# Attention with a Fourier layer on eight cores: DFT products moved behind the layer norm, and the exponentials allowed four blocks ahead instead of two

### Which function is being tuned?

```python
xn = _layernorm(x)                       # x: (8, 4096, 1024) f32
# attention, 16 heads of 64
q, k, v = (xn @ W.T + b for W, b in ...) # reshaped to heads
attn = softmax(einsum('bhqd,bhkd->bhqk', q, k) / 8)
a = einsum('bhqk,bhkd->bhqd', attn, v) @ Wo.T + bo
# Fourier layer, w complex 1024 x 1024
f = real(ifft(fft(xn) @ w)) + bias
return x + a + f
```

### What does the change do?

In the first stage, the eight groups of matmuls and their evictions go from between the tiles into a stage of their own behind the 32 tiles; their loads are issued when the tiles are done. The transposes get four PSUM buffers for two. In the attention stage, exponential u waits for the sum of block u - 4 and not u - 2, and for the product with v of block u - 4 at every u and not u - 3 at even u; and each sum on VectorE now waits for VectorE's own operation before it.

```diff
-            tps = [tp0, tp1]
+            tps = [tp0, tp1, tp2, tp3]
...
-                        if tj >= 2:
-                            tp_, jp = (tj - 2) // 8, (tj - 2) % 8
-                            te.wait_ge(semDV, dv_tile_base(tp_) + 7 + jp + 1)
+                        if tj >= 4:
+                            tp_, jp = (tj - 4) // 8, (tj - 4) % 8
+                            te.wait_ge(semDV, dvB + tp_ * NDV + 7 + jp + 1)
                         TE.inc(te.transpose(
-                            tps[j % 2][:],
+                            tps[j % 4][:],
                             xstage[:, j * 128:(j + 1) * 128], ident))
-                    if t % 4 == 3:
-                        a = t // 4
-                        if a >= 1:
-                            te.wait_ge(semDV, dvP[("p0ev", a - 1)])
-                        te.wait_ge(semL[a % 2], mL1[a])
-                        for k in range(8):
...
+            @blk.tensor
+            def _(te):
+                te.wait_ge(semDV, p1a["dv"])
+                for a in range(8):
+                    if a >= 1:
+                        te.wait_ge(semDV, dvB + a * 5)
+                    te.wait_ge(semL[a % 2], mL1[a])
+                    for k in range(8):
...
             @blk.gpsimd
             def _(g):
                 g.wait_ge(semIN, in_done)
+                g.wait_ge(semDV, p1a["dv"])
+                g.wait_ge(semTE, p1a["te"])
                 for a in range(8):
                     base = (a % 2) * 2048
                     if a >= 2:
-                        g.wait_ge(semTE, teP[("p0", a - 2)])
+                        g.wait_ge(semTE, teB + (a - 1) * 8)
...
                     for u in range(NP * NKC):
                         sc.wait_ge(semTE, teM[(q, "sc", u)])
                         if u >= 4:
-                            if u % 2 == 0:
-                                sc.wait_ge(semTE, teM[(q, "pv", u - 3)])
+                            sc.wait_ge(semTE, teM[(q, "pv", u - 4)])
+                            sc.wait_ge(semDV,
+                                       dvM[("ps", (u - 4) // NKC,
+                                            (u - 4) % NKC)])
                         elif q > 0:
                             sc.wait_ge(semTE, teM[(q - 1, "pv", 252 + u)])
-                        if u >= 2:
-                            sc.wait_ge(semDV,
-                                       dvM[("ps", (u - 2) // NKC,
-                                            (u - 2) % NKC)])
-                        elif q > 0:
-                            sc.wait_ge(semDV, dvM_prev[("ps", 7, 30 + u)])
+                            sc.wait_ge(semDV, dvM_prev[("ps", 7, 28 + u)])
                         AC.inc(sc.activation(PT[u % 4], SA[u % 2][:],
                                              AF.Exp, bias=lnbias, scale=0.125))
...
+                            v.wait_ge(semDV, DV.v)
                             if kc <= 1:
                                 DV.inc(v.tensor_copy(PS[kc % 2], PT[u % 4]))
```

More of the change, by code:

```diff
@@ L219, in build_nc @@
             mx1a[t] = _sxv[t % 2]
[L220 to L229, removed]
-            if t % 4 == 3:
-                a = t // 4
-                _dvv += 5
-                dvP[("p0ev", a)] = _dvv
-        teP = {}
         with (
@@ L238, in build_nc @@
             nc.psum_tensor("tp1", [128, 128], F16) as tp1,
-            nc.psum_tensor("pgr", [128, 1024], F32) as pgr,
-            nc.psum_tensor("pga", [128, 1024], F32) as pga,
-            nc.psum_tensor("pgb", [128, 1024], F32) as pgb,
+            nc.psum_tensor("tp2", [128, 128], F16) as tp2,
+            nc.psum_tensor("tp3", [128, 128], F16) as tp3,
             nc.Block() as blk,
         ):
-            tps = [tp0, tp1]
+            tps = [tp0, tp1, tp2, tp3]
             dvB, acB, teB = DV.v, AC.v, TE.v
-            def dv_tile_base(t):
-                return dvP[("tile", t)] - NDV
             @blk.tensor
@@ L253, in _ @@
                 for t in range(NTT):
-                    te.wait_ge(semDV, dv_tile_base(t) + 7)
+                    te.wait_ge(semDV, dvB + t * NDV + 7)
                     for j in range(8):
                         tj = t * 8 + j
-                        if tj >= 2:
-                            tp_, jp = (tj - 2) // 8, (tj - 2) % 8
-                            te.wait_ge(semDV, dv_tile_base(tp_) + 7 + jp + 1)
+                        if tj >= 4:
+                            tp_, jp = (tj - 4) // 8, (tj - 4) % 8
+                            te.wait_ge(semDV, dvB + tp_ * NDV + 7 + jp + 1)
@@ L260, in _ @@
                         TE.inc(te.transpose(
-                            tps[j % 2][:],
+                            tps[j % 4][:],
                             xstage[:, j * 128:(j + 1) * 128], ident))
-                    teP[("tr", t)] = TE.v
-                    if t % 4 == 3:
-                        a = t // 4
-                        if a >= 1:
-                            te.wait_ge(semDV, dvP[("p0ev", a - 1)])
-                        te.wait_ge(semL[a % 2], mL1[a])
-                        for k in range(8):
[L270 to L297, removed]
@@ L304, in _ @@
                     if t >= 1:
-                        sc.wait_ge(semDV, dv_tile_base(t - 1) + 2)
+                        sc.wait_ge(semDV, dvB + (t - 1) * NDV + 2)
                     AC.inc(sc.activation(xsq, xs, AF.Square))
-                    sc.wait_ge(semDV, dv_tile_base(t) + 6)
+                    sc.wait_ge(semDV, dvB + t * NDV + 6)
                     AC.inc(sc.activation(st_lnv, st_var, AF.Ln, bias=epsb))
@@ L315, in _ @@
                     xs = x0 if t % 2 == 0 else x1
-                    b = dv_tile_base(t)
                     v.wait_ge(semX[t % 2], mx1a[t])
@@ L330, in _ @@
                     if t >= 1:
-                        v.wait_ge(semTE, teP[("tr", t - 1)])
+                        v.wait_ge(semTE, teB + t * NT1)
                     DV.inc(v.tensor_scalar(xstage, xs, st_mean, st_rstd,
@@ L334, in _ @@
                     for j in range(8):
-                        v.wait_ge(semTE, teP[("tr", t)] - 8 + j + 1)
+                        v.wait_ge(semTE, teB + t * NT1 + j + 1)
                         DV.inc(v.tensor_copy(
                             XNT[:, j * T + t * 128:j * T + (t + 1) * 128],
[L338 to L355, removed]
+                            tps[j % 4][:]))
             @blk.sync
@@ L360, in _ @@
                     if t >= 2:
-                        s.wait_ge(semDV, dv_tile_base(t - 2) + 7)
+                        s.wait_ge(semDV, dvB + (t - 2) * NDV + 7)
                     sX[t % 2].inc(s.dma_start(
@@ L365, in _ @@
                     assert sX[t % 2].v == mx1a[t]
+        p1a = dict(dv=DV.v, te=TE.v, ac=AC.v)
+        if phases < 2:
+            _final(nc, [(semIN, IN.v), (semX0, sX[0].v), (semX1, sX[1].v)])
+            return nc
+        mL1 = {}
+        _lv = [c.v for c in L]
+        for a in range(8):
+            _lv[a % 2] += 32
+            mL1[a] = _lv[a % 2]
+        with (
+            nc.psum_tensor("pgr", [128, 1024], F32) as pgr,
+            nc.psum_tensor("pga", [128, 1024], F32) as pga,
+            nc.psum_tensor("pgb", [128, 1024], F32) as pgb,
+            nc.Block() as blk,
+        ):
+            teB, dvB = TE.v, DV.v
+            @blk.tensor
+            def _(te):
+                te.wait_ge(semDV, p1a["dv"])
+                for a in range(8):
+                    if a >= 1:
+                        te.wait_ge(semDV, dvB + a * 5)
+                    te.wait_ge(semL[a % 2], mL1[a])
+                    for k in range(8):
+                        base = (a % 2) * 2048
+                        wrs = A16[:, base + k * 128:base + (k + 1) * 128]
+                        wis = A16[:, base + 1024 + k * 128:
+                                  base + 1024 + (k + 1) * 128]
+                        C = [CSR[:, k * 1024 + h * 512:k * 1024 + (h + 1) * 512]
+                             for h in range(2)]
+                        S = [CSR[:, 8192 + k * 1024 + h * 512:
+                                 8192 + k * 1024 + (h + 1) * 512]
+                             for h in range(2)]
+                        st, sp = (k == 0), (k == 7)
+                        te.matmul(pgr[:, 0:512], wrs, C[0], start=st, stop=False)
+                        te.matmul(pgr[:, 512:1024], wrs, C[1], start=st,
+                                  stop=False)
+                        te.matmul(pga[:, 0:512], wrs, S[0], start=st, stop=sp)
+                        te.matmul(pga[:, 512:1024], wrs, S[1], start=st, stop=sp)
+                        te.matmul(pgr[:, 0:512], wis, S[0], start=False, stop=sp)
+                        te.matmul(pgr[:, 512:1024], wis, S[1], start=False,
+                                  stop=sp)
+                        te.matmul(pgb[:, 0:512], wis, C[0], start=st, stop=sp)
+                        TE.inc(te.matmul(pgb[:, 512:1024], wis, C[1],
+                                         start=st, stop=sp))
```

(15 more changed lines are left out.)

### What did one profiled run look like?

The page is one execution under the profiler, slowest core; times in us unless marked ns, Lnnn a source line. Parts: engine busy times, 40 slices in busy tenths (PEclk is TensorE's granted clock), DMA queues, the critical chain, the costliest instruction groups (busy, mean ns, idle before and its releaser), DMA issues.

```text
span 4240.3 us, 47487 instructions; the slowest of 8 cores (4206.5 to 4240.3 us)
## 1 busy us (share of the span) xinstructions
PE 2669.6 (63%) x12224; PEld 881.4 (21%) x12224; DVE 2207.3 (52%) x3167; ACT 2147.6 (51%) x2146; POOL 234.5 (6%) x444
## 2 busy tenths in 40 slices
PE   2444797789666566646665665566566656656664
PEld 1111343334212112111211211121121112111111
DVE  3444132332466366636653664566366636644663
ACT  1111000000588278828864883688288638846882
POOL 1000112201000100010000001000100000000000
PEclk9666898999789679968986997898698869977896
DMA  3121133211400330051016003400510160034003
GB/s 95 50 53 42 40 131 86 62 20 63 127 1 1 74 116 1 1 143 46 1 25 164 1 1 63 127 1 1 130 59 1 21 169 1 1 60 134 1 1 75
DMA packets 95990, 231.78 MB, mean 55 GB/s; under 512 B 12736, under 2 KB 12752, under 8 KB 95744
## 3 DMA queue, kind: packets, MB, share of 16 engines
q0 software_dynamic: 45056, 111.29, 11.8%
q1 hardware_dynamic: 50688, 117.46, 8.8%
HBM read 220.32 MB, written 52.43 MB: 64 GB/s over the span
## 4 chain that ended last, share of the span: by engine, by line
ACT 26%; PE 19%; DVE 12%; DMA 10%; issue 7%; DVEq 0%; ACTq 0%; SPq 0%; POOL 0%; POOLq 0%
ACT a L914 12%; ACT xstaget L914 11%; PE pOu L818 6%; PE pSB L791 6%; DMA wo_sbt<-woT 6%; DVE rcptt L951 5%; DMA bigA<-v_scr 4%; ACT pt2t L914 2%; DVE a L936 1%; DVE zf32t L949 1%; PE pSA L888 1%; DVE a L934 1%; DVE a L973 1%; DVE a L970 1%; DVE scltt L941 1%
## 5 line engine op out<-in xcount | busy, mean ns | idle before, releaser
L914 ACT ACTIVATE a<-pSA,lnbiast 128x1024 f16<-128x1024 f32 x512 | 570.4, 1114 | 564.0 <-PE pSA L796 556.9
L936 DVE TENSOR_TENSOR a<-a 128x1024 f16<-128x1024 f16 x896 | 620.0, 692 | 326.3 <-ACT a L914 326.3
L791 PE MATMUL pSA<-a,bigB 64*128 64x512 f16 x1024 | 428.9, 419 | 561.9 <-ACT pt2t L914 393.3
L914 ACT ACTIVATE pt2t<-pSA,lnbiast 128x1024 f16<-128x1024 f32 x512 | 570.4, 1114 | 369.6 <-DVE a L934 363.3
L914 ACT ACTIVATE xstaget<-pSB,lnbiast 128x1024 f16<-128x1024 f32 x512 | 569.9, 1113 | 23.7 <-PE pSB L796 22.6
L914 ACT ACTIVATE a<-pSB,lnbiast 128x1024 f16<-128x1024 f32 x512 | 570.2, 1114 | 6.7 <-PE pSB L796 6.5
L791 PE MATMUL pSB<-a,bigB 64*128 64x512 f16 x1024 | 422.8, 413 | 201.3 <-ACT xstaget L914 103.1
L818 PE MATMUL pOu<-a,bigA 128*64 128x512 f16 x1024 | 445.1, 435 | 52.0 <-DMA bigA<-v_scr 45.8
L936 DVE TENSOR_TENSOR a<-a,pt2t 128x1024 f16<-128x1024 f16 x512 | 354.3, 692 | 215.0 <-ACT pt2t L914 215.0
L936 DVE TENSOR_TENSOR a<-a,xstaget 128x1024 f16<-128x1024 f16 x512 | 354.3, 692 | 189.2 <-ACT xstaget L914 189.2
L823 PE MATMUL pOu<-a,bigA 128*64 128x512 f16 x1024 | 447.3, 437 | 0.0
(11 more groups left out here) (141 smaller groups left out, 3657.9 us busy)
## 6 DMA issues: line engine op xcount, KB each, us to landing
bigA<-v_scr SPq DMA_DIRECT2D x256, 256.0 KB, 3.6
a<-x SPq DMA_DIRECT2D x64, 512.0 KB, 4.7
wo_sbt<-woT POOLq DMA_DIRECT2D x128, 256.0 KB, 4.6
part_scr<-a POOLq DMA_DIRECT2D x32, 512.0 KB, 3.0
a<-part_scr POOLq DMA_DIRECT2D x32, 512.0 KB, 6.8
out<-a SPq DMA_DIRECT2D x32, 512.0 KB, 4.7
q_scr<-qstaget POOLq DMA_DIRECT2D x64, 128.0 KB, 2.6
v_scr<-vstaget POOLq DMA_DIRECT2D x32, 256.0 KB, 2.3
```

What stands on the lines that cost most here:

```text
L791: te.matmul(sset[:, 0:512], KT[0:64, pr * T + kc * 128:pr * T + (kc + 1) * 128], QTs[0:64, pr * 512:(pr + 1) * 512], start=True, stop=True)
L914: AC.inc(sc.activation(PT[u % 4], SA[u % 2][:], AF.Exp, bias=lnbias, scale=0.125))
L936: DV.inc(v.tensor_add(PS[kc % 2], PS[kc % 2], PT[u % 4]))
```

### What were the times without the change?

| what | before |
|---|---|
| time, median of 2 runs | 4295.87 us (4250.73 and 4341.01) |
| the profiled execution's own time | 4242.19 us |
| its span, slowest core | 4240.3 us (cores 4206.5 to 4240.3) |
| busy: PE, DVE, ACT | 2669.6, 2207.3, 2147.6 us |
| exponentials (L914) | 2048, mean 1.11 us |
| chain that ended last | ACT 26%, PE 19%, DVE 12%, DMA 10% |
| granted TensorE clock, mean | 0.827 |
| load of one weight tile of the first round, issue to landing | median 4.3 and 5.5 us |

### What was predicted before the run?

ScalarE was taken to pace the attention stage and VectorE the first stage. Terms 112 + 32 + 10 - 8 = 146 us off about 4,250 gave 4,105 us, range 4,050 to 4,185.

### What happened to the run time?

Faster: a run takes 3.5% less time than it did.

| what | before | after |
|---|---|---|
| median time | 4253.31 us (10 runs) | 4096.48 us (11 runs) |
| profiled execution's own time | 4242.19 us | 4091.96 us |
| span of the slowest core | 4240.3 us | 4090.1 us |
| granted TensorE clock, mean | 0.827 | 0.853 |

The ratio after to before is 0.9651, 95% interval 0.9628 to 0.9674: about 148 us less of 4,250. Executions in which one die was disturbed are left out of every ratio here, so a median over all runs can lie above what the ratio says.

A forecast was written before the change was run, and what follows sets the result against it.

The forecast's parts named there:

- The stop gets two exponentials shorter: Attention, head-pair changes: blocks 2 and 3 of a new pair run inside ScalarE's stop, 56 x 2.0 = 112 us off.
- The wait ahead of each sum: Attention, VectorE: the new wait costs some 0.17 us per sum; 0.86 us stays under ScalarE's 1.00 us, so nothing.
- off the path, nothing: Attention: VectorE works off its backlog of four within about a dozen blocks, so the wait adds nothing.
- The strongest way to a slower kernel: Attention: wait over 0.31 us, VectorE paces all 2,048 blocks, 307 us lost, 4,410 us; slower by over 2% given 0.03.
- Four transpose buffers: First stage: four buffers for two take most of the 48.7 us that the copies waited, say 32 us off.
- The clock in the moved DFT groups: First stage: denser matmuls may keep the clock up, up to 2.5 us for each of eight groups, say 10 us off.
- The exposed weight load: First stage, moved DFT groups: the first weight load is no longer hidden, about 8 us added.

### Why was the prediction right?

The kernel was forecast at 4,105 us (4,050 to 4,185) and takes 4,096 us, a ratio of 0.9651. The main cause is that ScalarE, which paces the attention stage, may run four blocks ahead of VectorE's sums instead of two, so that two exponentials of 1.00 us each run inside its stop at each of 56 changes of head pairs: with the attention loops changed and nothing else the kernel took 0.9743 of the time before (109 us less), and with three blocks ahead instead of four 0.9885 (49 us less). A change of head pairs is where the attention stage goes from one pair of heads to the next; the stop there is ScalarE standing still until VectorE has normalised the old pair and takes up the new one.

**The stop gets two exponentials shorter.** Two blocks more ahead should move two exponentials into each stop: forecast 56 x 2.0 = 112 us. ScalarE's waits at the changes fell from 363.3 to 257.3 us (106.0 us). As medians over the cores the attention stage got 105.5 us shorter with the whole change, and 95.5 and 102.4 us in two profiles of the attention loops changed alone. VectorE's chain over the change, with a reciprocal of 3.34 us in it, is no shorter: from the last exponential before it to the one that ends the stop it is 7.96 us, and was 7.65 us. More lookahead fills the stop and leaves its cause. That each block ahead is worth one exponential is shown by the amounts: none, one and two more blocks shortened the stage by 0, 51 and 96 to 106 us.

**The wait ahead of each sum was forecast to cost nothing; it costs a little.** While ScalarE sets the pace, a sum of 0.69 us comes every 1.00 us, so VectorE stands still 0.31 us before it and the wait hides in that, as forecast. But the step "off the path, nothing" missed the first sum of a pair: it comes right behind the chain for which ScalarE is standing still. With the wait put one operation back (for the operation before the last), ScalarE restarted 0.85 us after the start of the cast in front of it, and 1.04 us with it. That is 0.2 x 56 = 11 us. The time from the last exponential of a pair to the sixth of the next, over all 56 changes, agrees: 613.2 us after, 603.3 us with the wait put one operation back. It is too little to show in the time of the whole kernel (ratios 0.9651 and 0.9658 to before). The strongest way to a slower kernel, a wait of over 0.31 us with VectorE pacing all blocks, was far off: working off its backlog, VectorE starts a sum every 0.79 us with the wait (1941.24, 1942.03), where 0.86 us was forecast, and every 0.60 us with the wait put one operation back, under the 1.00 us of ScalarE either way.

These are rows from VectorE alone in its backlog, after:

```profile
1941.24 0.69 DVE L923 TENSOR_TENSOR a<-a,pt2t 128x1024 f16<-128x1024 f16 x1
1941.71 1.10 ACT L900 ACTIVATE a<-pSB,lnbiast 128x1024 f16<-128x1024 f32 x1
...
1942.03 0.69 DVE L923 TENSOR_TENSOR a<-a,xstaget 128x1024 f16<-128x1024 f16 x1
```

The Trainium skill, "VectorE: DVE Perf Modes", section "The DRAIN you can't avoid", measured that a semaphore wait between chained VectorE copies costs nothing extra; for these f16 sums the traces differ, 0.79 against 0.60 us from start to start (the second still with a wait, for the operation before the last). The same section says that VectorE's own order does not make it safe to read what the operation before wrote; no run here shows that.

**Four transpose buffers.** With four PSUM buffers for the transposes instead of two, VectorE's copies out of them should wait less: forecast 32 us of the 48.7 us that they waited. With the buffers put back to two and the rest of the first stage as after, the second round started at 468.5 instead of 428.7 us: 39.8 us. The commonest distance between two tiles was 8.18 us before and 6.96 us after, and 32 x 1.22 us are 39 us. The mechanism was right and the term 8 us too small. It was sized by the waits alone, and they did fall by 32.8 us (52.2 to 19.4 us, from 50 to 450 us); eight copies one behind the other also take less time than four pairs. The copies of one tile before (the first and the last pair of four, 2.60 us from 150.41 to 153.01), then of one tile after (1.36 us):

```profile
150.41 0.35 DVE L336 COPY bigA<-tp 128x128 f16<-128x128 f16 x2 [0.62 <-PE tp L260]
...
152.63 0.38 DVE L336 COPY bigA<-tp 128x128 f16<-128x128 f16 x2 [0.36 <-PE tp L260]
```

```profile
150.95 1.36 DVE L280 COPY bigA<-tp 128x128 f16<-128x128 f16 x8 [0.62 <-PE tp L240]
```

**The clock in the moved DFT groups: the step that failed.** With the eight groups of DFT matmuls moved behind the tiles, the forecast was 10 us back from denser matmuls that keep the clock up. They did not: VectorE's evictions still stand between the groups, TensorE idles 4.2 us at each (29.2 us in 7), and the granted clock falls each time. The timeline of TensorE in one group after:

```profile
286.51 0.38 PE L332 MATMUL pgr<-bigB,a 128*128 128x512 f16 x1 [4.17 <-DVE bigB L356]
286.72 0.38 PE L333 MATMUL pgr<-bigB,a 128*128 128x512 f16 x1
286.94 0.59 PE L335 MATMUL pga<-bigB,a 128*128 128x512 f16 x1
287.32 0.63 PE L336 MATMUL pga<-bigB,a 128*128 128x512 f16 x1
287.75 0.63 PE L337 MATMUL pgr<-bigB,a 128*128 128x512 f16 x1
...
290.56 0.38 PE L336 MATMUL pga<-bigB,a 128*128 128x512 f16 x1
290.78 0.38 PE L337 MATMUL pgr<-bigB,a 128*128 128x512 f16 x1
```

The matmuls start 0.22 us apart (2.4 GHz), then 0.43 us (1.2 GHz), then 0.22 us again, about eight of them slow in this group. Over the 64 groups of all eight cores 8.6 of a group's 64 matmuls started at the slow distance before the change and 11.0 after, and a group lasted 15.8 us from its first to its last start before and 16.3 us after; at 0.22 us throughout it would be some 14 us, by an estimate from that distance. So the move gave 0.5 us a group away to the lower clock, 4 us in all, and the term has the wrong sign. That the clock follows how busy TensorE has been is what the Trainium skill states in "TensorE: Matmul & The Clock Gate", section "What's actually happening"; the trace agrees. Besides, a group before began while VectorE was still at the last copies of its tile (its first matmul started at 169.01 us, the last two copies at 169.00), and now it waits for the evictions in full; VectorE waited 123.4 / 8 = 15.4 us for a group before and, the first one left out, (140.5 - 24.7) / 7 = 16.5 us after.

**The exposed weight load.** With the groups moved, TensorE waits for the first weights. Forecast 8 us, measured 9.4 us. Together with the groups' 1.1 us each (9 us over 8) that makes the cost of the move, some 18 us. With the groups moved and two buffers kept, the second round started 17.3 us later and the kernel was 8 us slower (1.002).

**The sum.** Forecast 112 + 32 + 10 - 8 = 146 us. By the ratio the kernel gained 148 us (138 to 158), but not by these terms. The first stage gave 451.2 - 428.5 = 22.7 us (39.8 less the move's 17) where 32 + 10 - 8 = 34 us were forecast, attention 105.5 us where 112 were: 128 us, 18 less than forecast. That the sum still came so near is luck. Some 10 us more were gained between the end of the first stage and the start of attention (641.6 against 631.1 us), where the code is the same, and the rest lies within the interval. The kernels whose first stage is as before spread from 633 to 642 us there, so those 10 us can't be put down to the change. What they are stays open, as does the 12 us by which the attention stage with its old loops differed from profile to profile.

### What carries over to other kernels?

When a pacing engine stops at a periodic chain on another engine, each further buffer that it may fill is worth one of its operations per stop, as long as its inputs are ready there; count the stops and multiply. Then look for what stands ahead of those inputs: here ScalarE still waited 1.76 us in a stop, since TensorE's program puts the sums of the old pair's denominators ahead of the new pair's scores. Take the two halves of a compound change apart: moving work "out of the way" of an engine that does it in series anyway gained nothing here and exposed a load (8 us slower by itself), while the buffers that came with the move made the first stage's whole gain (39.8 us). Before the change the groups' three PSUM tensors of 128 x 1024 f32 stood beside the two transpose buffers, and four buffers beside them were not run; whether the move was needed for the buffers is open. A wait is free where an engine has slack, and is paid in full at the one operation that another engine is waiting for.

### What was not expected of the hardware?

With a wait for the operation just before it, each f16 sum of 128 x 1024 on VectorE started 0.79 us after the last, with a wait for the one before that 0.60 us, though each lasts 0.67 to 0.69 us in the records: they overlap when the wait allows it. And exponentials lengthened from 1.11 to 1.18 to 1.23 us in the run-up to some changes of head pairs in the kernels with the new attention loops (1.12 us at most in the kernel before), while their starts stayed 1.00 us apart: a longer record was no slower pace.
